# A selective state-space layer with routed experts: delta*u and a quarter of the B products move from VectorE to GpSimd

## The diff under test

GpSimd makes w = delta*u (task DW, at base-4) into a new SBUF tile `wsb`. ScalarE copies it into PSUM (`wp`, task DM at base-3) once VectorE is done with the last pair's. The first pair's `wp` stays with VectorE. In each unit the fourth chunk's B product is made by GpSimd from `wsb`, three chunks ahead, right behind its C product; VectorE makes the other three. The staging tile `yr` for expert rows goes from two buffers to one. The diff, without the hunks that only declare semaphores:

```diff
...
 R_STATE, R_U, R_DELTA, R_YD = 6, 12, 4, 16
+POOLED = CH - 1
+PRODUCT_AHEAD = POOLED
...
 C_ID, C_TRI, C_ONE = 0, P, 2 * P
...
              XS=1, XM=1, XR=2, XP=2, XN=3)
-BEFORE = dict(D=7, DX=6, DE=5, DP=5, DM=3)
+BEFORE = dict(D=7, DX=6, DE=5, DP=5, DW=4, DM=3)
 XT_BEFORE, Y_AFTER, B_AFTER = 2, 1, 2
...
 FIRST = ("XM", "XS", "UA", "FG", "OL", "E", "DP", "T", "XN", "G", "UC", "OM", "XR", "XP", "D", "XT", "X",
-         "CH", "B", "LG", "U", "BL", "RT", "RO", "TA", "DE", "RP", "OF", "GA", "SC", "OA", "O", "DX", "SU",
+         "CH", "B", "LG", "U", "BL", "RT", "RO", "TA", "DE", "DW", "RP", "OF", "GA", "SC", "OA", "O", "DX", "SU",
          "OP", "LN", "XA", "Y", "BA", "BE", "DM", "EV", "OQ")
...
               ("T", 2), ("XP", 0), ("TA", 2), ("XN", 0),
-              ("D", 0), ("DX", 0), ("DE", 0), ("DP", 0), ("T", 3), ("LG", 0), ("LG", 1), ("DM", 0)]
+              ("D", 0), ("DX", 0), ("DE", 0), ("DP", 0), ("DW", 0), ("T", 3), ("LG", 0), ("LG", 1), ("DM", 0)]
     at[0] = [("TA", 3), ("G", 0, 1), ("T", 4), ("TA", 4), ("GA", 0, 1), ("T", 5), ("TA", 5),
...
     at[1] = [("LG", 5)]
...
+def on_vector(chunks):
+
+    return chunks - on_gpsimd(chunks)
+
+
+def on_gpsimd(chunks):
+
+    return (chunks + CH - 1 - POOLED) // CH
+
+
 def ordinal(task):
...
     return [t for t in ORDER if t[0] == task[0]].index(task)
...
         ud = sb("ud", [P, 2, STEPS])
+        wsb = sb("wsb", [P, 2 * STEPS])
         st = sb("st", [P, R_STATE, CW])
...
         cb = sb("cb", [P, STATES * STEPS])
...
         ebr = sb("ebr", [P, 2, HID])
-        yr = sb("yr", [P, 2, HID])
+        yr = sb("yr", [P, HID])
         fg = sb("fg", [P, TB, HID])
...
                 if which == 0:
-                    if b:
-                        sp.wait_ge(wb_done, last + 1)
+                    if b and c == POOLED:
+                        sp.wait_ge(pb_done, on_gpsimd(last + 1))
+                    elif b:
+                        sp.wait_ge(wb_done, on_vector(last + 1))
                     src = bc[b, c * CW:(c + 1) * CW]
...
                 else:
...
                 sp.wait_ge(freed["E"], k + 1)
-                sp.dma_start(ys[k * P:(k + 1) * P, :], yr[:, k % 2, :]).then_inc(s_ys[k % 2], 16)
+                sp.dma_start(ys[k * P:(k + 1) * P, :], yr[:, :]).then_inc(s_ys, 16)
...
                 if b:
...
             pool.wait_ge(const_half, 1)
+
+            def product(q):
+
+                i, c = divmod(q, CH)
+                pool.wait_ge(l_b[c], 16 * (i // JT + 1))
+                pool.wait_ge(w_done, i // 2 + 1)
+                if q >= R_STATE:
+                    pool.wait_ge(nsum_done, q - R_STATE + 1)
+                nc.gpsimd.tensor_tensor(state(q), wsb[:, (i % 2) * STEPS:(i % 2 + 1) * STEPS].unsqueeze(1).broadcast_to([P, NC, STEPS]),
+                                        bb[:, c * CW:(c + 1) * CW].rearrange("p (n t) -> p n t", n=NC),
+                                        ALU.mult).then_inc(pb_done, 1)
+
             for q, tasks in PLAN:
...
                     i, c = divmod(q, CH)
...
                                             ALU.mult).then_inc(cm_done, 1)
+                    if (q + PRODUCT_AHEAD) % CH == POOLED and q + PRODUCT_AHEAD < CHUNKS:
+                        product(q + PRODUCT_AHEAD)
                 for t in tasks:
...
                         nc.gpsimd.tensor_tensor(d, d, spx[:, :], ALU.add).then_inc(delta_done, 1)
+                    if t[0] == "DW":
+
+                        p = t[1]
+                        pool.wait_ge(delta_done, p + 1)
+                        pool.wait_ge(silu_u, p + 1)
+                        if p:
+                            pool.wait_ge(wp_done, p)
+                            pool.wait_ge(pb_done, 2 * p)
+                        nc.gpsimd.tensor_tensor(wsb[:, :], pair(dl, p, R_DELTA), pair(ur, p, R_U), ALU.mult).then_inc(w_done, 1)
                     if t[0] == "SC":
...
                         if t[1] == 0:
...
                         if b == 0:
-                            pool.wait_ge(s_ys[0], 16 * ((ETILES + 1) // 2))
-                            pool.wait_ge(s_ys[1], 16 * (ETILES // 2))
+                            pool.wait_ge(s_ys, 16 * ETILES)
                         if b == 1:
...
                         if b == 2:
...
                             act.wait_ge(w_done, before + 1)
+                            if before == 0:
+                                act.wait_ge(wp_done, 1)
                             act.wait_ge(ud_done, 2 * before + 2)
...
                         for h in range(2):
...
                         last.then_inc(freed["D"], 1)
+                    if t[0] == "DM" and t[1]:
+
+                        p = t[1]
+                        act.wait_ge(w_done, p + 1)
+                        act.wait_ge(wb_done, on_vector(2 * CH * p))
+                        nc.scalar.activation(wp[:, :], wsb[:, :], ACT.Copy).then_inc(wp_done, 1)
                     if t[0] == "DE":
...
                         p = t[1]
...
                 dve.wait_ge(l_b[c], 16 * (i // JT + 1))
-                dve.wait_ge(w_done, i // 2 + 1)
+                dve.wait_ge(wp_done, i // 2 + 1)
                 if q >= R_STATE:
...
                 nc.vector.tensor_tensor(state(q), wp[:, (i % 2) * STEPS:(i % 2 + 1) * STEPS].unsqueeze(1).broadcast_to([P, NC, STEPS]),
...
                 dve.wait_ge(exp_done, q + 1)
-                dve.wait_ge(wb_done, q + 1)
+                if q % CH == POOLED:
+                    dve.wait_ge(pb_done, on_gpsimd(q + 1))
+                else:
+                    dve.wait_ge(wb_done, on_vector(q + 1))
                 nc.vector.tensor_tensor_scan(st[:, q % R_STATE, :], dA[q % 2][:, :], st[:, q % R_STATE, :], 0.0,
...
-            def delta_u(p):
-
-                d = pair(dl, p, R_DELTA)
-                dve.wait_ge(delta_done, p + 1)
-                dve.wait_ge(silu_u, p + 1)
-                if p:
-                    dve.wait_ge(wb_done, 2 * CH * p)
-                nc.vector.tensor_tensor(wp[:, :], d, pair(ur, p, R_U), ALU.mult).then_inc(w_done, 1)
+            def first_delta_u():
+
+                dve.wait_ge(delta_done, 1)
+                dve.wait_ge(silu_u, 1)
+                nc.vector.tensor_tensor(wp[:, :], pair(dl, 0, R_DELTA), pair(ur, 0, R_U), ALU.mult).then_inc(wp_done, 1)
...
                 if 0 <= q < CHUNKS:
...
                         product(1)
-                    if q + 2 < CHUNKS:
+                    if q + 2 < CHUNKS and (q + 2) % CH != POOLED:
                         product(q + 2)
...
                     n = ordinal(t)
...
                         place()
-                    if t[0] == "DM":
-                        delta_u(n)
+                    if t == ("DM", 0):
+                        first_delta_u()
                     if t[0] == "Y":
...
                         i = t[1]
...
                     if t[0] == "EV":
-                        if n >= 2:
-                            dve.wait_ge(s_ys[n % 2], 16 * (n // 2))
-                        nc.vector.tensor_tensor(yr[:, n % 2, :], m[:, 0:HID], ebr[:, n % 2, :],
+                        if n:
+                            dve.wait_ge(s_ys, 16 * n)
+                        nc.vector.tensor_tensor(yr[:, :], m[:, 0:HID], ebr[:, n % 2, :],
                                                 ALU.add).then_inc(freed["E"], 1)
...
                         if h == 0:
-                            pe.wait_ge(wb_done, CHUNKS)
+                            pe.wait_ge(wb_done, on_vector(CHUNKS))
                         else:
...
                         for tt in range(TB):
```

More of the change, by code:

```diff
@@ L296, in ssm_moe_program @@
         s_zero, s_bc, s_scat = sem("s_zero"), sem("s_bc"), sem("s_scat")
-        s_ys = [sem(f"s_ys{s}") for s in range(2)]
+        s_ys = sem("s_ys")
         s_out = [sem(f"s_out{t}") for t in range(TB)]
-        exp_done, wb_done, scan_done, cm_done, nsum_done = (sem(n) for n in (
-            "exp_done", "wb_done", "scan_done", "cm_done", "nsum_done"))
+        exp_done, wb_done, pb_done, scan_done, cm_done, nsum_done = (sem(n) for n in (
+            "exp_done", "wb_done", "pb_done", "scan_done", "cm_done", "nsum_done"))
         filled = {n: sem(f"filled_{n}") for n in PE_KINDS + ("LG", "BL", "OQ", "OL")}
@@ L311, in ssm_moe_program @@
         spx_done, spe_done, spl_done = sem("spx_done"), sem("spe_done"), sem("spl_done")
-        delta_done, w_done = sem("delta_done"), sem("w_done")
+        delta_done, w_done, wp_done = sem("delta_done"), sem("w_done"), sem("wp_done")
         y_taken = sem("y_taken")
```

## What the kernel has to compute

```python
xn = layernorm(x)                                    # 4 x 256 tokens, 512 wide
u, gate = split(xn @ W_in.T)                         # 1024 channels each
u = silu(conv4(u) + conv_b)                          # causal, per channel, 4 taps
dt, B, C = rmsnorm of the parts (32, 16, 16) of u @ Wx.T
delta = softplus(dt @ Wdt.T + dt_bias)               # (4, 256, 1024)
# per batch, channel d, state n (16 of them), step t:
state[t] = exp(delta[t] * A) * state[t-1] + (delta[t] * u[t]) * B[t]
y[t] = sum over n of state[t] * C[t]
s = ((y + u * D_param) * silu(gate)) @ W_out.T
g = silu(expert_of_argmax(xn))                       # 8 experts of 512 x 512, top 1
out = x + s * g
```

## Baseline

| what | before |
|---|---|
| time, median of 3 | 586.66 us |
| span of the profiled execution | 587.6 us |
| VectorE (DVE) busy | 540.8 us (92%) |
| TensorE (PE) busy | 453.4 us (77%) |
| ScalarE (ACT) busy | 356.6 us (61%) |
| GpSimd (POOL) busy | 352.0 us (60%) |
| chain that ended last | DVE 18% of the span, issue 11%, PE 9%, ACT 1% |

### One profiled run, no edit

The page is one execution under the profiler, slowest core; times in us unless marked ns, Lnnn a source line. Parts: engine busy times, 40 slices in busy tenths (PEclk is TensorE's granted clock), DMA queues, the critical chain, the costliest instruction groups (busy, mean ns, idle before and its releaser), DMA issues. The chain is left out here.

```text
span 587.6 us, 6948 instructions
## 1 busy us (share of the span) xinstructions
PE 453.4 (77%) x2176; PEld 336.2 (57%) x2176; DVE 540.8 (92%) x509; ACT 356.6 (61%) x781; POOL 352.0 (60%) x181
## 2 busy tenths in 40 slices
PE   3979998969787999969766778688773574675975
PEld 2746856656554766646446656557563563563843
DVE  4756999999999999999999999999999999999982
ACT  1346567747867466657867657666965658574530
POOL 1203538857456376556558676775467698677680
PEclk9987798989899899989998799998988687889979
DMA  8569002745328870345018300030015221000010
GB/s 273 240 241 321 2 33 93 250 145 204 117 71 300 312 251 19 143 136 205 20 48 312 125 19 1 2 89 1 1 49 187 72 73 54 0 1 18 2 54 36
DMA packets 21476, 66.38 MB, mean 113 GB/s; under 512 B 2784, under 2 KB 3040, under 8 KB 19264
## 3 DMA queue, kind: packets, MB, share of 16 engines
q1 hardware_dynamic: 18336, 57.02, 27.8%
q0 software_dynamic: 2256, 8.13, 3.9%
q10 hardware_dynamic: 848, 0.79, 0.5%
HBM read 53.74 MB, written 12.19 MB: 112 GB/s over the span
## 5 line engine op out<-in xcount | busy, mean ns | idle before, releaser
L462 POOL TENSOR_TENSOR st<-st,cb 128x1024 f32<-128x1024 f32 x128 | 301.5, 2359 | 176.1 <-DVE st L701 155.7
L701 DVE TENSOR_TENSOR_SCAN st<-dA,st 128x1024 f32<-128x1024 f32 x128 | 291.3, 2275 | 2.9 <-ACT dA L539 2.8
L539 ACT ACTIVATE dA<-dl,ch 128x255 f32<-128x255 f32 x512 | 212.7, 464 | 114.0 <-DVE st L701 112.5
L693 DVE TENSOR_TENSOR st<-wp,bb 128x1024 f32<-128x1024 f32 x128 | 152.8, 1194 | 0.7 <-DMA bb<-bc_by_state 0.7
L889 PE MATMUL yp<-cst,st 128*128 128x128 f32 x1024 | 149.8, 307 | 4.1 <-POOL st L462 4.1
L889 PEld LDWEIGHTS yp<-cst,st 128*128 128x128 f32 x1024 | 139.3, 162 | 12.0 <-POOL st L462 5.5
L889 PE MATMUL yp<-cst,ud 128*128 128x128 f32 x64 | 15.3, 327 | 76.3 <-DVE ygt L857 76.1
L886 PE MATMUL mp<-shared,yd 128*128 128x256 f32 (+1 forms) x224 | 64.2, 441 | 9.7 <-ACT yd L622 5.5
L886 PE MATMUL mp<-xnt,wu 128*128 128x256 f32 x256 | 64.6, 412 | 1.0 <-ACT xnt L575 0.7
L886 PE MATMUL mp<-wg,xnt 128*128 128x512 f32 x128 | 59.7, 610 | 2.9 <-DVE fg L870 2.1
L886 PEld LDWEIGHTS mp<-shared,yd 128*128 128x128 f32 x224 | 44.3, 204 | 25.2 <-issue 12.7
(11 more groups left out here) (93 smaller groups left out, 325.8 us busy)
## 6 DMA issues: line engine op xcount, KB each, us to landing
shared<-in_exp_w SPq DMA_DIRECT2D x15, 1024.0 KB, 5.0
bb<-bc_by_state SPq DMA_DIRECT2D x16, 512.0 KB, 5.4
cb<-bc_by_state SPq DMA_DIRECT2D x16, 512.0 KB, 6.6
tokens_by_expert<-xr POOLq DMA_DIRECT2D x1, 3840.0 KB, 13.5
xg<-tokens_by_expert SPq DMA_DIRECT2D x15, 256.0 KB, 5.3
ebr<-in_exp_b SPq DMA_DIRECT2D x15, 256.0 KB, 5.3
expert_rows<-yr SPq DMA_DIRECT2D x15, 256.0 KB, 2.1
shared<-in_x SPq DMA_DIRECT2D x8, 256.0 KB, 9.0
```

The source lines that it names most:

```text
L462: nc.gpsimd.tensor_tensor(st[:, q % R_STATE, :], st[:, q % R_STATE, :], cb[:, c * CW:(c + 1) * CW], ALU.mult).then_inc(cm_done, 1)
L539: last = nc.scalar.activation(dA[q % 2][:, n * STEPS + 1:(n + 1) * STEPS], dl[:, i % R_DELTA, 1:STEPS], ACT.Exp, scale=ch[:, j, at:at + 1])
L693: nc.vector.tensor_tensor(state(q), wp[:, (i % 2) * STEPS:(i % 2 + 1) * STEPS].unsqueeze(1).broadcast_to([P, NC, STEPS]), bb[:, c * CW:(c ...
L701: nc.vector.tensor_tensor_scan(st[:, q % R_STATE, :], dA[q % 2][:, :], st[:, q % R_STATE, :], 0.0, ALU.mult, ALU.add).then_inc(scan_done, 1)
```

## Expected

The prediction took VectorE to bound the kernel: 587 us, less 61 of work removed, plus 23 for the new chain and 8 for TensorE and the yr buffer, gives 557 us, range 542 to 573.

## Timing with the edit

Run time went down by 2.7%.

The changed kernel takes 573.36 us (median of 4 runs, 571.62 to 573.93) against 587.9 us for the kernel before in the same comparison; the ratio is 0.9731, 95% interval 0.9707 to 0.9755. The ratios here are estimates over the runs of both kernels and not quotients of the two medians. The forecast was 557 us with a range of 542 to 573. The direction held, and the gain was about half of the forecast one: the time is 16 us above the likeliest case and 0.36 us above the upper end. The forecast started from the 586.66 us measured first; the ratio applied to that gives 570.9 us, just inside the range.

The account below looks back on a forecast made before the run.

Parts of the forecast that it names:

- VectorE as the bound: Where the change acts, from 200 to 300 us, VectorE was busiest at 97.5 us, against TensorE's 87.0.
- Work removed, 61 us: On VectorE's queue: 32 of 128 products go, 36 us, and 15 of 16 delta*u, 25 us.
- The chain once a pair, 23 us: Before each pair's first product, VectorE waits on GpSimd's three steps and ScalarE's copy; scans slip: 23 us over 15 pairs.
- TensorE and the single yr buffer, 8 us: In the loop TensorE, at 87 of 100 us, can't follow, and one yr buffer costs a little: together 8 us.
- Slower because GpSimd falls behind the scans: GpSimd, with ten products a pair, stalls VectorE over 4 us a pair: about 592 us; chance of slower 0.05.

## Looking back

### Why the direction was right and the size was not

The forecast had VectorE as the bound, took 61 us of work off it, gave 23 us back in a new chain once a pair and 8 us elsewhere, and came to 557 us. Measured were 573.36 us. In the terms of that sum, and by the profiled spans (587.6 us before, 571.6 after), 4.8 us less were removed, the chain gave back 9.5 us more and the rest 0.3 us less. That is 14.0 of the 14.6 us between 557 and 571.6; the rest is the start at 587.

**VectorE as the bound: right.** It was busy for 92% of the span, and the time fell when work left it.

**Work removed, 61 us: a little too high.** The durations of the two kinds of instruction fell by 61.5 us (products 152.8 to 115.4, delta*u 24.8 to 0.7), but neighbours overlap, and VectorE's busy time fell by 56.2, from 540.8 to 484.6 us. The forecast priced the 15 delta*u that moved at 1.67 us each of VectorE's queue; their mean duration was 1.61, and the queue time is less by the overlap.

**The chain once a pair, 23 us: the right mechanism, undersized, and this is the step that failed.** The mechanism was that GpSimd does a C product, the pooled product (the fourth chunk's B product, which it now makes) and w, ScalarE copies, and VectorE's first product of the pair waits. The trace shows it, with 25.5 us of direct waits and 7.0 us more of scans that wait for exponentials (2.8 to 9.8), 32.5 us in all, 2.2 us a pair where the forecast had 1.5. Four things were left out of the sum. The steps from engine to engine cost 0.03 to 0.17 us each, so that even in an undisturbed pair the chain took 7.0 us, not 6.6, and VectorE waited 1.48 us. GpSimd is not always free when the chain starts: in five of the 15 pairs the C product began 1.4 to 2.6 us after its scan had ended, as GpSimd still had earlier work, the addition for the next delta in each. Four gathers stand ahead of w in one pair, and VectorE waits 6.56 us there. And ScalarE, in two pairs, copies 3.4 and 3.5 us after w is ready, since Silu calls and table loads stand ahead of the copy; VectorE waits 2.16 and 2.61 us there.

**TensorE and the single yr buffer, 8 us: about the right size for the wrong reason.** The forecast had TensorE fall behind the shorter loop and the single buffer cost a little. All other idle time of VectorE grew by 7.7 us. The waits that TensorE ended grew only from 15.4 to 16.1 us and the yr buffer cost 0.8 us. The rest is mainly ScalarE, late by 2.3 us more for the convolution and by 2.7 us for the expert rows, and B rows that landed 2.2 us later.

**Slower because GpSimd falls behind the scans: did not happen.** GpSimd's busy time rose from 352.0 to 443.7 us, close to the 448 forecast, and scans waited 0.7 us for pooled products.

**The main cause of the outcome.** The change takes 56.2 us of busy time off the bounding engine, and 40.2 us of idle time come back, 32.5 by the new hand-over and 7.7 by other waits, which leaves 16.0 us of span. The largest single part of what was given back, 18.0 of the 40.2 us, comes from the place of w in GpSimd's queue and not from the amount of work: with the pooled product and w made ahead of the C product of their chunk, with the same work on every engine (VectorE 484.6 us in both, GpSimd 442.9 against 443.7), the kernel took 555.97 us and the span was 18.0 us shorter, with 8.3 us instead of 25.5 us of waiting for wp. The counter-test agrees: when VectorE made wp itself again, with 26.6 us more to do and GpSimd's work unchanged, the kernel took 569.17 us, still under the 573.36 of the change, as the waits for wp were gone. The Trainium skill, PSUM — Partial Sum Buffer, section "Engine vs sequencer instructions", says that the queues of ScalarE, VectorE and GpSimd are strictly first in, first out; the traces here agree, as w, with its inputs ready, stood behind four gathers for 4.8 us, and with w put ahead of them VectorE's wait in that pair was 1.85 us instead of 6.56.

**What w and the products bring apart.** With w alone moved the kernel took 577.03 us and the span fell by 11.0: 22.5 us of busy time gone, 11.5 us of idle time back. The expectation had been 562 to 568 us. Its wait for wp was small, 6.7 us; the remaining 4.8 us of idle time are spread over B rows, ScalarE and TensorE, and no run separates them.

**Left open.** With the pooled product and w made first, VectorE still idles 69.0 us against 46.8 before. Of that 8.3 us are waits for wp and 6.6 us for pooled products. Two of the waits for wp, 4.8 us together, stand behind ScalarE's Silu calls and not behind GpSimd; whether the copy put ahead of those calls wins them back was not tested, nor was a second `wsb` tile, with which w would not have to follow the pooled product. Whether GpSimd, busy for 96.5 of the 100 us from 400 to 500, has become the pace there was not tested either.

### What to carry to other kernels

When work moves from the bounding engine to a helper, add up the helper's queue in front of each result that the bounding engine will wait for, from the moment the helper can start, with its routine work and its rare long tasks, and put the urgent result first: here the order alone was worth 18 us, more than the 16 us that the whole change had brought. GpSimd, busy for 78% of the span, did not set the pace here, but a result that it delivers just in time is late by whatever stands ahead of it; the same held for ScalarE's copy. And judge each half of a change apart: work freed on the bounding engine comes back only as far as the next engine's results are there.

### What was not expected of the hardware

VectorE's multiply of two SBUF tiles takes very different times beside a busy GpSimd. In the kernel before, the 512-column delta*u took 0.68 to 2.20 us, 1.55 in the mean. With GpSimd given the pooled products as well, and VectorE making wp, it took 0.67 to 4.58 us and 1.88 in the mean. Here is one of them, from the timelines of GpSimd and VectorE in that kernel:

```profile
457.43 2.35 POOL L480 TENSOR_TENSOR st<-wsb,bb 128x1024 f32<-128x1024 f32 x1
```

```profile
457.84 2.49 DVE L837 TENSOR_TENSOR wp<-dl,ur 128x512 f32<-128x512 f32 x1
```

It starts 0.41 us after GpSimd's product and ends at 460.33, 0.55 us after that product's end at 459.78; beside an idle GpSimd it took 0.68 us in the kernel before. The longest one, 4.58 us, ran through the rest of a C product and the whole pooled product behind it, and again ended 0.56 us after. GpSimd is held up too: its 1024-column products took up to 2.82 us in that kernel and at most 2.39 in the others. The B product with `wp` in PSUM hardly feels the same neighbour: 1.194 us before, 1.203 with the change. The Trainium skill, SBUF — State Buffer, section "Who interferes with whom", says that a VectorE instruction with two SBUF inputs contends with a GpSimd instruction that reads SBUF, and that one with at most one SBUF input, outside the two-port modes, does not; these traces agree. This speaks for the copy of w into PSUM, at 0.60 us of ScalarE a pair, but no run here let VectorE's B products read w from SBUF, so what the copy is worth is not shown.
